# One-core Flamingo block with eight routed experts: batch one's rows and slots ahead of batch two's heads, experts 4 and 5 scaled by ScalarE, tokens of the lanes named in halves

**Trace summary.** The page is one execution under the profiler, slowest core; times in us unless marked ns, Lnnn a source line. Parts: engine busy times, 40 slices in busy tenths (PEclk is TensorE's granted clock), DMA queues, the critical chain, the costliest instruction groups (busy, mean ns, idle before and its releaser), DMA issues.

```text
span 139.8 us, 2911 instructions
## 1 busy us (share of the span) xinstructions
PE 99.8 (71%) x1014; PEld 64.9 (46%) x1014; DVE 92.1 (66%) x265; ACT 70.9 (51%) x186; POOL 83.1 (59%) x114
## 2 busy tenths in 40 slices
PE   5999999969963389313959479994599979873000
PEld 2532452325521345101326369992399979862000
DVE  3668762999698899999134375743475677773083
ACT  3235568993998535067013283563458497850000
POOL 7354929999999943878878400077553565557000
PEclk9999999999997558996589955999559999999955
DMA  3689999990000000112999234510017997301273
GB/s 100 146 270 359 366 387 369 325 318 24 2 0 0 5 0 0 38 57 108 398 375 373 79 80 91 123 43 38 38 50 312 356 358 290 137 38 56 88 269 113
DMA packets 15772, 22.97 MB, mean 164 GB/s; under 512 B 1713, under 2 KB 9884, under 8 KB 15758
## 3 DMA queue, kind: packets, MB, share of 16 engines
q1 hardware_dynamic: 13566, 19.41, 40.7%
q0 software_dynamic: 1248, 2.57, 5.2%
q10 hardware_dynamic: 944, 0.82, 1.8%
HBM read 7.08 MB, written 7.32 MB: 103 GB/s over the span
## 4 chain that ended last, share of the span: by engine, by line
PE 41%; POOL 18%; DVE 18%; issue 6%; another core or an unknown queue 6%; ACT 4%; DMA 3%; POOLq 0%; DVEq 0%
PE bank L765 9%; POOL wall L495 9%; PE bank L763 8%; PE bank L764 6%; POOL raw L491 5%; PE bank L930 5%; ACT p L656 3%; PE bank L1011 3%; PE bank L779 2%; DMA p_hi<-made 2%; DMA made<-raw,z_rows 2%; DVE xln L1450 2%; PE bank L784 1%; POOL made L546 1%
## 5 line engine op out<-in xcount | busy, mean ns | idle before, releaser
L528 POOL DMA_INDIRECT sent<-rows,slot x16 | 18.7, 1166 | 8.4 <-issue 8.4
L546 POOL DMA_INDIRECT made<-raw,z_rows x15 | 15.0, 1000 | 11.5 <-DVE raw L1438 10.6
L656 ACT ACTIVATE p<-bank,spare_raw 128x128 f32<-128x128 f32 x60 | 17.1, 375 | 8.7 <-PE bank L765 5.4
L495 POOL TENSOR_TENSOR wall<-raw,wall 128x512 f16<-128x512 f32 x14 | 17.9, 1284 | 0.8
L542 POOL DMA_INDIRECT made<-raw,goes_to x8 | 8.1, 1016 | 16.1 <-DVE raw L1438 14.6
L1430 DVE SCALAR_TENSOR_TENSOR p<-p 128x512 f16<-128x512 f32 x23 | 15.9, 692 | 0.8
L1438 DVE COPY raw<-bank 128x128 f32<-128x128 f32 x23 | 6.6, 288 | 14.6 <-PE bank L765 10.2
L656 ACT ACTIVATE p<-bank,turned 128x128 f32<-128x128 f32 x32 | 9.1, 382 | 11.1 <-PE bank L765 7.8
L1428 DVE TENSOR_SCALAR p<-p 128x512 f16<-128x512 f32 x23 | 9.8, 428 | 6.9 <-ACT p L656 6.7
L763 PE MATMUL bank<-raw,spare_raw 128*128 128x128 f16 x60 | 12.0, 232 | 1.5 <-issue 1.2
L763 PE MATMUL bank<-spare_raw,p 128*128 128x128 f16 x60 | 11.4, 226 | 1.6 <-DVE p L1430 1.6
(11 more groups left out here) (248 smaller groups left out, 320.9 us busy)
## 6 DMA issues: line engine op xcount, KB each, us to landing
spare_raw<-wall SPq DMA_DIRECT2D x15, 546.0 KB
sent<-z_rows SPq DMA_DIRECT2D x1, 4128.0 KB, 17.1
...
sent<-rows,slot POOLq DMA_INDIRECT x16
```

The source lines that it names most:

```text
L495: gp.tensor_tensor(wall_e[:, e, lo:lo + I], raw[:, e, :], wall_e[:, e, hi:hi + I], ALU.subtract).then_inc(w_split, 1)
L528: gp.indirect_dma_start(sent, bass.IndirectOffsetOnAxis(ap=slot[:, b, t, k:k + 1], axis=0), rows[:, b, t, k, :], None).then_inc(scattered[ ...
L546: gp.indirect_dma_start(made, bass.IndirectOffsetOnAxis(ap=z_rows[:, j, ID_AT:ID_AT + 1], axis=0), o_blk[:, E + j, :], None).then_inc(put, 16)
L656: ac.activation(h32[n % 3][:, c, :], up_bank[n % 3][:, c * P:(c + 1) * P], ACT.Gelu, bias=bias, scale=1.0 / W_SCALE).then_inc(gelu_done, 1)
```

**Timings so far.**

| | before |
|---|---|
| median of 3 runs | 142.31 us (141.51 to 144.27) |
| profiled execution | 141.54 us, of which the span of the core is 139.8 us |
| mean granted TensorE clock over the span | 0.863 of 2.4 GHz |
| PE busy | 99.8 us (71%), 1014 matmuls |
| DVE busy | 92.1 us (66%) |
| ACT busy | 70.9 us (51%) |
| POOL busy | 83.1 us (59%) |

**Task.**

```python
x = x + tanh(g_xattn[0]) * xattn(layernorm(x), ctx, ctx, Wq, bq, Wk, bk, Wv, bv, Wo)
x = x + tanh(g_ffn[0]) * ffn(layernorm(x), Wg, W1, b1, W2, b2)

# ffn: xt is (1024, 128)
logits = xt @ Wg.T                                  # (1024, 8)
topk_logits, topk_idx = top_k(logits, 2)
w = softmax(topk_logits)
gates = zeros((1024, 8)).at[rows, topk_idx].add(w)
h = gelu(einsum('th,ehi->tei', xt, W1) + b1)        # 512 inner features
o = einsum('tei,eih->teh', h, W2) + b2
y = einsum('te,teh->th', gates, o)
```

**Patch.** Experts 4 and 5 instead of 6 are scaled by ScalarE. GpSimd does four scatters instead of two ahead of `rstd_of(3)`. Its first write to `made` no longer waits for the names of all lanes but for those of experts 0 to 3. On VectorE and TensorE the work of both batches is put in another order.

```diff
-    BY_ACT = (6, 7)
+    BY_ACT = (4, 5, 7)
...
-            scatter(0, 0, *places[0:2])
+            scatter(0, 0, *places[0:4])
             rstd_of(3)
-            scatter(0, 0, *places[2:])
+            scatter(0, 0, *places[4:])
...
-            pool.wait_ge(goes_done, 1)
             for n in range(E):
+                pool.wait_ge(goes_done, n // A + 1)
                 pool.wait_ge(o_kept, n + 1)
...
             weights_high(5)
+            weights_scaled(4)
+            weights_scaled(5)
             max_rows(1)
...
-            weights_scaled(6)
             weights_high(7)
             weights_scaled(7)
             normalise(zln, x1, 0, B, zln_done)
             rows_high(0)
-            o_high(1)
             rows_again(0)
...
                           scale=B2_SCALE).then_inc(b2_hi_done, 1)
+            o_high(1)
...
-                for half in range(2):
-                    pe.wait_ge(lanes_last[half], T)
+                pe.wait_ge(lanes_last[experts[0] // A], T)
+                if experts[0] >= A:
+                    pe.wait_ge(goes_done, 1)
...
             pe.wait_ge(p_lo_done, G + 2)
             keep_busy(3, bank[7])
+            pe.wait_ge(p_lo_done, G + 3)
+            keep_busy(2, bank[7])
             values(1)
             ranks(0)
-            keep_busy(2, bank[7])
+            keep_busy(5, bank[7])
             transpose_heads(1)
             keep_busy(3, bank[7])
             attention_out(1)
-            for t in range(T // 2):
-                for half in range(2):
-                    spread(0, t, half)
+            for half in range(2):
+                spread(0, 0, half)
+            keep_busy(5, bank[7])
             ranks(1)
-            keep_busy(6, bank[7])
-            for t in range(T // 2, T):
+            keep_busy(3, bank[7])
+            for t in range(1, T):
                 for half in range(2):
                     spread(0, t, half)
             for t in range(T):
                 spread(1, t, 0)
+            tell(0, 1, 2, 3)
             up(0)
             up(1)
...
-                if n < A:
-                    tell(2 * n, 2 * n + 1)
+                if n < 2:
+                    tell(A + 2 * n, A + 2 * n + 1)
...
-            def name_lanes():
+            def name_lanes(half):
...
-                dve.wait_ge(told_ps, A)
+                dve.wait_ge(told_ps, 1 + 2 * half)
...
+            shift_of(0, B + 1)
             p_low(1, 3)
-            shift_of(0, B + 1)
             choose(0)
+            rows_low(0)
+            locate(0)
             normalise_heads(1, 0)
             normalise_heads(1, 1)
-            locate(0)
             lanes(0)
             count_chosen()
-            rows_low(0)
+            place_early(0)
+            o_low(1)
             gate_constants()
-            o_low(1)
-            place_early(0)
-            place_early(1)
             scale_gap(0)
+            split_weights(1, 0)
             residual(1)
             choose(1)
             b2_low()
             locate(1)
             shift_of(1, B + 2)
+            lanes(1)
+            place_early(1)
+            rows_low(1)
             scale_gap(1)
-            list_spares()
-            split_weights(1, 0)
-            rows_low(1)
-            split_weights(1, 1)
-            lanes(1)
             place_early(2)
             place_early(3)
             for t in range(T):
                 place_last(t, 0)
             tell_tokens(0)
             tell_tokens(1)
+            list_spares()
+            split_weights(1, 1)
             first_low(0)
+            name_lanes(0)
...
-                if n == 5:
-                    name_lanes()
+                if n == 4:
+                    name_lanes(1)
```

7 lines of the change are left out of this document (4 added, 3 removed).

**Effect.** Change in run time: -5.1%.

The changed kernel takes 134.97 us (median of four runs, 134.45 to 137.78) against 142.81 us of before beside it: a ratio of 0.949, 95% interval 0.939 to 0.959. Measured twice more it was 0.959 (0.937 to 0.980) and 0.948 (0.941 to 0.955) of before. Medians are of all runs, but a ratio and its interval leave out, on both sides, the slow runs (more than 1.5% above the kernel's fastest), so a ratio is not the quotient of the two medians beside it. Forecast were 139.4 us, 2.9 us less than before; measured were 7.8 us less. The profiled execution took 137.78 us (span 136.0 us, against 139.8).

A forecast was written before the change was run, and what follows sets the result against it. No engine was the limit: the front's chain ran through GpSimd's scaling, VectorE's order and TensorE's slow-clock spreads to `up(0)`. 2.5 + 0.4 = 2.9 us off 141.54 gave 138.6, or 139.4 us against the median; range 133.9 to 142.8.

The forecast's parts named there:

- GpSimd's `rstd` and the shift: Front: four multiplications (3.1 us) leave GpSimd ahead of `rstd_of(2)`, whose result comes at about 43.2 instead of 45.83 us.
- ScalarE's copies in its idle time: Front: ScalarE's four added copies, 2.15 us, fit its idle 2.41 us ahead of `maxT` at 34.65; priced at nothing.
- VectorE to A: VectorE until the first half's last `place_last` ends (A): 64.6 to 65.4 instead of 66.85, a gain of 1.4 to 2.2 us.
- `up(0)`: TensorE's first block starts at 70.3, 2.5 us earlier (1.4 to 4.2), the clock falling but returning during the last spreads.
- so this alone is worth nothing: GpSimd's first write to `made` can follow block 0, but its last write still waits for the last block: no gain.
- Rival 1: Blocks: stalls beside GpSimd's back-to-back DMAs; dissolving the burst of writes removes the second, 5 us more, 134.4 us; chance 0.22.
- Rival 4 (the loads): Spare loads beside `up(0)` and successors lengthen the stall from 3.2 to 8 us: 144.2 us; slower by any mechanism 0.09.
- The loads themselves: The seven spare loads start near 69.2 instead of 64.48 and are there near 81, hidden before `up(8)`.
- `maxT`, `rstd_of(3)` and the scatters beside the 0/1 matrices: Front: `maxT` stays near 34.65; scatters slowed at most 1.2 us more, delaying `rstd_of(3)` at most 0.6, within 1.5 us slack.

The follow-up runs named there:

- b_gaps: Kernel before with only three gaps (a four-element power and a wait) between batch two's GpSimd scatters; 137.73 us (before 141.78; 0.985).
- b_scaled: Kernel before with only the scaling changed: ScalarE makes experts 4 and 5, GpSimd expert 6; 138.55 us against 140.56 us of before.
- second trace: The changed kernel run once more, unedited, for another trace; 133.4 us (before 141.64; 0.959).
- b_names: Kernel before with only the names in halves, so writes to `made` start after the first half's names; 135.71 us (before 141.64; 0.963).
- loads_late: Changed kernel with the seven loads of spare weights held until blocks 0 and 1 are done; 143.28 us (before 141.64; 1.029).
- b_both: Kernel before with only names in halves and experts 4 and 5 scaled by ScalarE; 133.81 us (before 142.62; 0.941).
- scatter_late: Changed kernel with the last seven of GpSimd's sixteen scatters held until block 0's output is kept; 139.54 us (before 142.19; 0.993).

**Where the prediction was right and where it was wrong.**

**GpSimd's `rstd` and the shift: right.** The step said that `rstd` would be there 2.6 us earlier. Counted from the first `maxT` it starts 22.67 us on before, 20.11 and 19.62 us after: 2.6 and 3.05 earlier. The first scatter comes 3.2 and 3.7 us earlier (3.8 said). Its sum for GpSimd's end had a slip, 43.2 + 6.7 = 49.9 where it wrote 49.7, on which nothing hung.

**ScalarE's copies in its idle time: right.** From the first `maxT` to the second are 12.96 us before, and 13.53, 12.97 and 12.98 after.

**VectorE to A: a little too much.** A is 45.16 us from the first `maxT` before, 44.25 and 43.76 after: 0.9 and 1.4 us, where 1.4 to 2.2 stood. Eight of the ten traces of this front say 1.3 to 1.45.

**`up(0)`: the size about right, its reasons half wrong.** 2.5 us was said (1.4 to 4.2) and 1.5 to 2.2 measured, or 0.1 to 0.9 against the front of `b_gaps`; so its size is known to about 1 us only. Eight spreads took 3.57 us, the 1.2 GHz level, as said, and the clock came back within the last eight (2.08 to 2.44 us), also as said. But `b_scaled` shows that the scaling alone gives 3.0 (2.75 at A), and that the moved steps, for which the prediction had worked out a gain at each station, take 0.9 back (1.3 to 1.45 at A). Where they take it is VectorE's order: A is 42.41 us from the first `maxT` in `b_scaled` (61.35 + 1.41 - 20.35), 1.35 us earlier than in the changed kernel's second trace, where `rows_low(1)` stands 1.63 us waiting for ScalarE with `place_early` and `place_last` behind it.

**The step that failed: "so this alone is worth nothing".** The prediction let the first write to `made` follow block 0, noted that GpSimd's last write waits for the last block anyway, and priced the halves at nothing, with 0.4 us for the `tell`s beside it. They are worth 5.9 us by the medians of `b_names` (5.2 by its ratio); in its stretches 8.0 us are gained in (c) and 2.9 us lost in (b). The term that it needed stood in the rivals: the stall that TensorE has until 99.80 belongs to the burst of writes from 91.27 on the earlier trace rows. Rival 1 priced it at 5 us and at 0.22, held down by "from 54 to 72 scatters ran back to back with no such sign". That stretch was weaker evidence than it looked. The DMAs did not stand at 1.27 us throughout: five did from 58.16 to 63.30, then two beside the 0/1 matrices took 1.71 and 2.51 us, and a new run began at 68.13. And TensorE issued little: 13 instructions in 3.42 us, then none; an engine that hardly issues shows no stall. But it was not empty evidence either: VectorE was busy 3.19 of 3.42 us beside the five and did not stand. So a dense run does not stall by itself, and what must come with it is not shown.

**Luck.** The measured 134.97 us is within the range (133.9 to 142.8) only through its lower end, which came from rival 1, and it is close to that rival's 134.4 partly because its errors cancel: it had 5 us in the blocks, where 7.4 to 7.9 were gained, nothing for the 2.6 to 3.0 us lost behind `up(0)`, and 2.5 us for the front.

**Rival 4 (the loads): rejected** by `loads_late`. The stall did grow, as it said, from 3.2 to 7 us, but with no load beside it. The loads themselves left 1 us later than said, counted from the first `maxT` (68.98 - 20.52 = 48.5 in the second trace, 69.2 - 21.7 = 47.5 said). **`maxT`, `rstd_of(3)` and the scatters beside the 0/1 matrices**: the one scatter beside `place_last` takes 1.71 us (66.98) instead of 2.51, and `rstd_of(3)` is not late. The Trainium skill ("SBUF — State Buffer", section "SBUF: two separate sides") has GpSimd locked out of its descriptor writes while VectorE runs an operation in one of its two-port modes. The trace shows the wait, 1.71 us beside VectorE's 1.42 us of `place_last` and 0.96 us otherwise. But these matrices are TENSOR_TENSOR operations, and no run here shows in which mode they ran, so whether it is this lock stays open.

**Why the first stall costs more with the names in halves.** (b) is 2.6 to 3.0 us longer whenever they are (`b_names` against before, `b_both` against `b_scaled`), though in the last two GpSimd's scatters stand at the same times and ScalarE resumes at almost the same time (75.32 and 75.72). The rows show what stands behind the stall. In the kernel before VectorE makes the second half's 0/1 matrices and TensorE spreads them ahead of it:

```profile
74.18 1.89 PE L930 MATMUL bank<-p_lo,rows 128*128 128x512 f16 x8
```

In the changed kernel (second trace) VectorE stands in `name_lanes(0)` first, so the matrices and the spreads come behind the stall, and the spreads run at the 1.2 GHz level after TensorE's idle time:

```profile
75.51 0.16 DVE L1395 SCALAR_TENSOR_TENSOR empty_at<-bank,dump_no 128x4 f32<-128x4 f32 x1 [6.00 <-remote]
```

```profile
76.35 3.57 PE L931 MATMUL bank<-p_lo,rows 128*128 128x512 f16 x8 [3.44 <-DVE p_lo L1369]
```

Block 0's `down` waits behind them: from ScalarE's resuming to `keep_out` of block 0 are 2.69 us before and in `b_scaled`, 4.88 in `b_both` and 5.98 in the second trace. This is read from the rows; no run puts `name_lanes(0)` behind `place_last`.

**What stays open.** What else a dense run needs is not shown. In the traces at hand the stalls begin where TensorE issues many short matmuls: 33 in the microsecond ahead of the first one in the second trace (the `tell`s), 21 in the microsecond from 73 us in the kernel before, 28 a microsecond in `scatter_late`, against 13 in 3.42 us and none beside the scatters that did no harm. The `tell`s ahead of `up(0)` would then also be why the first stall begins earlier. No run changed TensorE's rate alone. Nor is it shown what the engines wait for inside a stall. The trace's instruction queues moved nothing between 66 and 81 us in the second trace, so no recorded load of instructions lies in its first stall. All runs here carry the profile's own records, so none can tell whether those take part; the Trainium skill ("NOTIFIC — the notification-queue block", section "7.1 Overflow: three behaviours, one of which stalls the engine") says that the block which writes such records always holds back its producers, inside the block, rather than lose one. No run here shows it.
